# Context and key weights in two joined loads, a last down product in column halves, and new queue orders

## The edit

The host joins batch 0's transposed context and Wk into one array, `front`, with 376 + 512 columns for each of two halves of the contraction. Two loads bring it in: half 0 on the SP queue, half 1 on the ACT queue behind the exponential's table load, in place of four loads on two queues. Tiles move in the raw weight places to make room (Wv and batch 1's context into place 0), and the conditions of the first two expert loads change with them. The bank list and the queues of all four engines get a new order up to the first expert. The last expert's down product is computed in two halves of 128 columns in two banks; its bias adds and the last combine products are cut the same way.

```diff
     @block.sync
-        sp.dma_start(cT[0][:, 0, :], ctxT[0, :, 0, :]).then_inc(s_ctx_in[0], 16)
+        sp.dma_start(front_s[0], front[:, 0, :]).then_inc(s_front_in[0], 16)
         sp.dma_start(x_in[:], x).then_inc(s_x_in, 16)
-        sp.wait_ge(s_warm, 1)
-        sp.dma_start(cT[0][:, 1, :], ctxT[0, :, 1, :]).then_inc(s_ctx_in[1], 16)
-        sp.wait_ge(s_ctx_in[0], 16)
+        sp.wait_ge(s_front_in[0], 16)
         sp.dma_start(Wq_s[:], Wq).then_inc(s_q_in, 16)
         sp.wait_ge(s_x_in, 16)
-        sp.dma_start(cT[1][:], ctxT[1]).then_inc(s_ctx1_in, 16)
-        sp.wait_ge(s_ctx_in[1], 16)
+        sp.dma_start(cT[1][:], ctxT).then_inc(s_ctx1_in, 16)
+        sp.wait_ge(s_front_in[1], 16)
         sp.dma_start(w_s[WV][:], Wv).then_inc(s_v_in, 16)
         ...
-        sp.wait_ge(s_made, max(turn("q", 0, 0), turn("q", 0, 1), turn("k", 0, 3)))
-        for w in (WK, WV):
-            sp.wait_ge(s_w_lo[w], 1)
+        sp.wait_ge(s_made, max(turn("q", 0, 0), turn("q", 0, 1)))
+        sp.wait_ge(s_w_lo[WV], 1)
+        sp.wait_ge(s_c_lo[1], 1)
         load_expert(0)
...
     @block.tensor
         def first_keys(c, i):
             if i == 0:
-                pe.wait_ge(s_ctx_in[c], 16)
-                pe.wait_ge(s_k_in[c], 16)
+                pe.wait_ge(s_front_in[c], 16)
...
+        def down_last(half):
+            e = E - 1
+            pe.wait_ge(s_hid, E)
+            if half == 1:
+                for b in range(B):
+                    pe.wait_ge(s_eo[b], e)
+            for f in range(FC):
+                first = 2 * PIECE + f * D + half * (D // 2)
+                mm = pe.matmul(bank(DOWN_BANKS[1 - half])[:, 0:D // 2], hid[:, e % 2, f, :],
+                               wraw[:, e % RING, first:first + D // 2], start=f == 0, stop=f == FC - 1)
+            mm.then_inc(s_dn_t, 1)
+
+        def combine_last(b, half):
+            pe.wait_ge(s_eo[b], E + half)
+            k, cut = EP - 1, columns_of(half)
+            mm = pe.matmul(bank(OUT_BANKS[b], N)[:, cut], cmb[:, b, k, :], eo[:, b, k % 2, cut],
+                           start=False, stop=half == 1)
+            if half == 1:
+                mm.then_inc(s_cb[b], 1)
...
         first_keys(0, 2)
         first_keys(0, 3)
+        first_keys(1, 2)
         transpose_x()
-        first_keys(1, 2)
         first_keys(1, 3)
+        project_k(1)
         project_q(0)
-        project_k(2)
+        project_v(0, 1)
         scores(0, 0)
         scores(0, 1)
-        project_k(1)
+        project_v(1, 2)
+        project_k(0)
+        project_k(3)
         project_q(1)
-        project_k(0)
+        project_v(1, 1)
         scores(0, 2)
-        project_v(1, 1)
         scores(0, 3)
...
-        down(E - 1)
-        for b in range(B):
-            combine(b, EP - 1)
+        for half in range(2):
+            down_last(half)
+        for half in range(2):
+            for b in range(B):
+                combine_last(b, half)
...
     @block.scalar
-        act.dma_start(w_s[WK][:, 0, :], Wk[:, 0, :]).then_inc(s_k_in[0], 16)
         act.wait_ge(s_const, 1)
         act.activation(spare[:], minus_half[:, 0:1], ACT.Exp)
-        act.dma_start(w_s[WK][:, 1, :], Wk[:, 1, :]).then_inc(s_k_in[1], 16)
-        context_hi(0)
-        weight_hi(WK)
+        act.dma_start(front_s[1], front[:, 1, :]).then_inc(s_front_in[1], 16)
+        weight_hi(WK)
+        context_hi(0)
         move_keys(0, 0)
-        move_keys(0, 1)
         context_hi(1)
+        weight_hi(WV)
         move_x()
-        weight_hi(WV)
-        move_keys(0, 3)
+        move_keys(0, 2)
+        move_keys(1, 1)
         move_queries(0)
-        move_keys(1, 2)
+        move_values(0, 1)
         exps(0, 0)
-        move_queries(1)
+        move_values(1, 2)
         exps(0, 1)
...
     @block.vector
+        def outputs_last(half):
+            e, cut = E - 1, columns_of(half)
+            dve.wait_ge(s_dn_t, E + half)
+            dve.wait_ge(s_bd_row[e % RING], 16 * (e // RING + 1))
+            for b in range(B):
+                need(dve, s_cb[b], e // 2 - 1)
+                dve.tensor_tensor(eo_at(e, b)[:, cut], bank(DOWN_BANKS[1 - half])[rows_of(b), 0:D // 2],
+                                  bd_row[rows_of(b), e % RING, cut], ALU.add).then_inc(s_eo[b], 1)
...
+        weight_lo(WK)
+        move_keys(0, 1)
         context_lo(0)
-        weight_lo(WK)
         norm_x()
         context_lo(1)
-        move_keys(0, 2)
         weight_lo(WV)
+        move_keys(0, 3)
         embedding_statistics(0)
+        embedding_statistics(2)
         pair_max(0, 0)
-        embedding_statistics(2)
-        move_keys(1, 1)
+        embedding_statistics(4)
         pair_max(0, 1)
-        embedding_statistics(4)
+        embedding_statistics(6)
         pair_inv(0, 0)
-        embedding_statistics(6)
+        embedding_variance()
+        move_keys(1, 0)
...
```

More of the change, by code:

```diff
@@ L48, in raw, with xattn_soft_moe, build @@
     return ap.bitcast(F32)
-def xattn_soft_moe(nc, x, ctxT, Wq, Wk, Wv, Wo, rows, cols_in, slot_embeds, experts, bd, out):
+def xattn_soft_moe(nc, x, front, ctxT, Wq, Wv, Wo, rows, cols_in, slot_embeds, experts, bd, out):
     with ExitStack() as stack:
-        build(nc, stack, x, ctxT, Wq, Wk, Wv, Wo, rows, cols_in, slot_embeds, experts, bd, out)
-def build(nc, stack, x, ctxT, Wq, Wk, Wv, Wo, rows, cols_in, slot_embeds, experts, bd, out):
+        build(nc, stack, x, front, ctxT, Wq, Wv, Wo, rows, cols_in, slot_embeds, experts, bd, out)
+def build(nc, stack, x, front, ctxT, Wq, Wv, Wo, rows, cols_in, slot_embeds, experts, bd, out):
     def sem(name):
@@ L97, in build @@
     Wq_s = at("Wq_s", [P, DC, INNER], place(0))
-    w_s = [at(f"w{w}_raw", [P, DC, INNER], place(0) + 4096 * (w + 1)) for w in range(2)]
+    front_tiles = at("front", [P, DC, MP + INNER], place(2))
+    front_s = [front_tiles[:, c, :] for c in range(DC)]
+    w_s = [front_tiles[:, :, MP:], at("wv_raw", [P, DC, INNER], place(0) + 4096)[:]]
     se_in = at("se_in", [P, ST, D], place(1))
     Wo_s = at("Wo_s", [P, IC, D], place(1) + 8192)
-    cT = [at(f"ctxT{b}", [P, DC, MP], place(2) + b * DC * MP * 4) for b in range(B)]
-    xn = at("xn", [N, B, D], place(2) + 6016)
-    xT = at("xT", [P, DC, B * N], place(2) + 8064)
+    cT = [front_tiles[:, :, 0:MP], at("ctxT1", [P, DC, MP], place(0) + 8192)[:]]
+    xn = at("xn", [N, B, D], place(2) + 7104)
+    xT = at("xT", [P, DC, B * N], place(2) + 9152)
     probs = [at(f"probs{b}", [N, H, M], place(3 + b)) for b in range(B)]
@@ L152, in build @@
     s_ident, s_const, s_warm = sem("ident_ready"), sem("const_ready"), sem("warming_up")
-    s_ctx_in, s_k_in = [sem(f"ctx0_{c}_loaded") for c in range(DC)], [sem(f"Wk_{c}_loaded") for c in range(DC)]
+    s_front_in = [sem(f"front{c}_loaded") for c in range(DC)]
     s_ctx1_in = sem("ctx1_loaded")
@@ L244, in eo_at, with columns_of @@
         return eo[rows_of(e % 2), b, e // 2 % 2, :]
+    def columns_of(half):
+        return slice(half * (D // 2), half * (D // 2) + D // 2)
     def by_expert(ap):
@@ L280, in load_expert @@
             sp.dma_start(bd_row[:, e % RING, :], bd[e:e + 1, :].partition_broadcast(P)).then_inc(s_bd_row[e % RING], 16)
-        sp.wait_ge(s_made, max(turn("q", 0, 0), turn("q", 0, 1), turn("k", 0, 3)))
-        for w in (WK, WV):
-            sp.wait_ge(s_w_lo[w], 1)
+        sp.wait_ge(s_made, max(turn("q", 0, 0), turn("q", 0, 1)))
+        sp.wait_ge(s_w_lo[WV], 1)
+        sp.wait_ge(s_c_lo[1], 1)
         load_expert(0)
-        for b in range(B):
-            sp.wait_ge(s_c_lo[b], 1)
+        sp.wait_ge(s_made, turn("k", 0, 3))
+        sp.wait_ge(s_w_lo[WK], 1)
+        sp.wait_ge(s_c_lo[0], 1)
         load_expert(2)
@@ L543, in _ @@
         first_keys(0, 3)
+        first_keys(1, 2)
         transpose_x()
-        first_keys(1, 2)
         first_keys(1, 3)
+        project_k(1)
         project_q(0)
-        project_k(2)
+        project_v(0, 1)
         scores(0, 0)
         scores(0, 1)
-        project_k(1)
+        project_v(1, 2)
+        project_k(0)
+        project_k(3)
         project_q(1)
-        project_k(0)
+        project_v(1, 1)
         scores(0, 2)
-        project_v(1, 1)
         scores(0, 3)
-        project_v(0, 2)
-        project_v(1, 2)
+        project_v(0, 0)
+        transpose_probs(0, 1)
+        transpose_probs(0, 0)
+        transpose_probs(0, 2)
         scores(1, 0)
-        project_k(3)
+        transpose_embeddings(1)
+        project_k(2)
         scores(1, 1)
[L562 to L565, removed]
+        project_v(1, 0)
         scores(1, 2)
-        scores(1, 3)
-        project_v(1, 0)
         transpose_probs(0, 5)
[L570 to L574, removed]
         transpose_probs(0, 3)
         transpose_probs(0, 4)
-        transpose_embeddings(1)
+        project_v(0, 2)
+        scores(1, 3)
+        transpose_embeddings(0)
+        attend_values(0, 0)
+        transpose_probs(1, 2)
+        attend_values(0, 1)
+        transpose_probs(1, 0)
```

(127 more changed lines are left out.)

## The computation

```python
# ln: layer norm without gain; x (16,112,256), ctx_1024 (16,375,256), everything float32
xn = ln(x)
q, k, v = xn @ Wq, ctx @ Wk, ctx @ Wv            # 512 wide, 8 heads of 64
x = x + softmax(q @ k.T * 64**-0.5) @ v @ Wo + bo # per head
h = ln(ln(x)) * norm_g + norm_b  # h is what is routed and gathered
se = (ln(slot_embeds) * slot_g + slot_b) * scale  # 16 experts x 64 slots
logits = h @ se.T
dispatch = softmax(logits, over tokens)
combine  = softmax(logits, over all 1024 slots)
slots = dispatch.T @ h
eout = (gelu(slots @ Wg + bg) * (slots @ Wu + bu)) @ Wd + bd   # by expert
x = x + combine @ eout
```

## Where the time went without the edit

| | |
|---|---|
| time, median of 3 (lowest, highest) | 171.71 us (170.59, 173.34) |
| the profiled execution's own time, and its span | 170.84 us, 169.3 us |
| spans of the eight cores | 167.4 to 169.3 us |
| PE / DVE / ACT / POOL busy | 155.3 / 91.2 / 80.3 / 63.5 us |
| mean granted TensorE clock, core 0 | 0.996 |
| gate and up products (L493) | 60.0 us, 512 instructions, 275 ns each |
| exponentials of the scores (L681) | 9.0 us, 16 of 572 ns |
| maximum of two heads' scores (L886) | 7.4 us, 8 of 935 ns |
| first key products (L335) | 8.4 us, 16 instructions, 665 ns each |
| bias adds of the expert outputs (L1018) | 13.5 us, 32 of 421 ns |

### One profiled run, no edit

One profiled execution on the slowest core, in us unless ns is written; L12 is line 12 of the kernel. 1 busy time (PEld: TensorE's weight loads), 2 busy tenths in 40 slices (PEclk: granted clock), 3 DMA queues, 4 the chain that ended last, 5 costly groups with the idle time before them and its releaser, 6 DMA issues.

```text
span 169.3 us, 3666 instructions; the slowest of 8 cores (167.4 to 169.3 us)
## 1 busy us (share of the span) xinstructions
PE 155.3 (92%) x1151; PEld 134.2 (79%) x1151; DVE 91.2 (54%) x218; ACT 80.3 (47%) x198; POOL 63.5 (37%) x88
## 2 busy tenths in 40 slices
PE   2699969999999968989999999999999999999982
PEld 1257736568888967548999999999999999999960
DVE  0266196576326547882656534768366263653542
ACT  3066166356631467677462526454563446543300
POOL 1011046789711134394032055425534455245000
PEclk9999999999999999999999999999999999999998
DMA  4989857930078995000009789999989996870001
GB/s 100 243 244 208 270 178 229 286 133 2 4 221 257 335 263 136 4 2 0 2 4 308 243 294 348 312 292 303 337 309 277 265 317 203 307 328 8 0 0 56
DMA packets 6578, 32.28 MB, mean 191 GB/s; under 512 B 736, under 2 KB 3392, under 8 KB 4384
## 3 DMA queue, kind: packets, MB, share of 16 engines
q1 hardware_dynamic: 6272, 31.53, 59.5%
q10 hardware_dynamic: 288, 0.52, 0.9%
HBM read 31.82 MB, written 0.23 MB: 189 GB/s over the span
## 4 chain that ended last, share of the span: by engine, by line
PE 79%; DMA 11%; DVE 5%; issue 2%; ACT 1%; DVEq 0%; ACTq 0%; SPq 0%
PE banks L493 34%; PE banks L310 7%; PE banks L311 6%; PE banks L312 6%; DMA se_in<-in_slot_embeds 5%; PE banks L534 4%; DMA Wq_s<-in_Wq 4%; PE banks L448 3%; PE banks L403 3%; PE banks L476 3%; PE banks L416 3%; PE banks L370 3%; DMA ctxT<-in_ctxT 2%; PE banks L427 2%; PE banks L395 1%
## 5 line engine op out<-in xcount | busy, mean ns | idle before, releaser
L493 PE MATMUL banks<-slots,weights_raw 128*128 128x128 f32 x512 | 60.0, 275 | 0.3 <-issue 0.3
L493 PEld LDWEIGHTS banks<-slots,weights_raw 128*128 128x128 f32 x512 | 59.1, 192 | 1.3 <-issue 0.9
L1194 POOL TENSOR_TENSOR down_halves<-weights_raw,down_halves 128x512 fp32r<-128x512 f32 x30 | 37.6, 1275 | 50.5 <-ACT down_halves L642 50.5
L1004 DVE SCALAR_TENSOR_TENSOR hidden<-banks,col_in,gate 128x128 f32<-128x128 f32 x64 | 18.0, 345 | 24.7 <-PE banks L493 24.7
L728 ACT ACTIVATE gate<-banks,col_in 128x128 f32<-128x128 f32 x64 | 18.4, 368 | 13.1 <-PE banks L493 13.1
L642 ACT ACTIVATE hidden_hi<-hidden 128x512 fp32r<-128x512 f32 x15 | 9.4, 630 | 29.0 <-DVE hidden L1004 29.0
L310 PE MATMUL banks<-down_halves,hidden_hi 128*128 128x256 f32 x60 | 18.2, 303 | 0.0
L312 PE MATMUL banks<-down_halves,hidden_lo 128*128 128x256 f32 x60 | 16.9, 282 | 0.0
L311 PE MATMUL banks<-down_halves,hidden_hi 128*128 128x256 f32 x60 | 16.9, 282 | 0.0
L825 DVE TENSOR_TENSOR hidden_lo<-hidden,hidden_hi 128x512 fp32r<-128x512 f32 x15 | 10.4, 692 | 10.0 <-ACT hidden_hi L642 9.9
L642 ACT ACTIVATE down_halves<-weights_raw 128x1024 fp32r<-128x1024 f32 x15 | 15.7, 1044 | 0.0
(11 more groups left out here) (116 smaller groups left out, 218.7 us busy)
## 6 DMA issues: line engine op xcount, KB each, us to landing
weights_raw<-in_experts SPq DMA_DIRECT2D x16, 1536.0 KB, 9.8
bd_row<-in_bd SPq DMA_DIRECT2D x16, 128.0 KB, 10.3
se_in<-in_slot_embeds SPq DMA_DIRECT2D x1, 1024.0 KB, 8.8
w_raw<-in_Wk ACTq DMA_DIRECT2D x2, 256.0 KB, 4.7
Wq_s<-in_Wq SPq DMA_DIRECT2D x1, 512.0 KB, 6.6
w_raw<-in_Wv SPq DMA_DIRECT2D x1, 512.0 KB, 6.1
Wo_s<-in_Wo SPq DMA_DIRECT2D x1, 512.0 KB, 9.1
ctxT<-in_ctxT SPq DMA_DIRECT2D x2, 188.0 KB, 4.6
```

Of the source, the lines that this page charges most:

```text
L493: mm = pe.matmul(dst[:, f * R:f * R + R], wraw[:, e % RING, first:first + P], expert_slots(c, e), start=c == 0, stop=c == DC - 1)
L1004: done = dve.scalar_tensor_tensor(out=hid[:, e % 2, f, :], in0=bank(GATE_UP_BANKS[UP])[:, f * R:f * R + R], scalar=bias_of(e, UP, f), in1= ...
L1194: done = pool.tensor_tensor(wd[:, e % DOWN_RING, 1, part], source, raw(wd[:, e % DOWN_RING, 0, part]), ALU.subtract)
```

## On the chip

Change in run time: +1.8%.

The change made the kernel slower. It took 174.83 us (median of 6 executions, 173.81 to 175.48) beside 172.13 us for the kernel before in the same comparison (one of whose six executions took 194.4 us): a ratio of 1.0175, 95% interval 1.0135 to 1.0215. The forecast was 169.7 us, 167.8 to 171.8. (Executions of 190 us and more, in which the cores of one die ran far slower than the rest, and executions more than 1.5% above the fastest of their kernel are left out of every ratio and of the times and counts further down.)

The account below looks back on a forecast made before the run. TensorE was taken to bound the kernel, busy 155.3 of 169.3 us, so only idle stretches could be filled. Gains of 0.1 + 0.4 + 1.0 + 0.35 + 0.2 = about 2.0 us of 171.7 gave 169.7 us, range 167.8 to 171.8.

Parts of the forecast that it names:

- For the routing order I count 0.2 us: Routing stage, ahead of the first expert: the new order of products was counted as 0.2 us won.
- The 1.5 us wait for a key move: Front: PE's wait for VectorE, late behind the embedding statistics; two value products put before it should win 1.0 us.
- The half microsecond forecast to be left: Second query product: PE would still stall 0.5 us for a bank that ScalarE empties behind the first exponentials.
- Joined loads: nothing or 0.1 us: Front: the 0.4 us wait for the context's second half should go, Wk's first half may land 0.3 us later.
- 0.4 us won for the transposed x: Front: a key product put ahead of PE's 0.4 us wait for the transposed x should win all of it.
- Halved last product: 0.3 to 0.4 us won: End: first half's adds run under the second half's product, last adds and product half as wide; 0.3 to 0.4 us.
- The named way to the other side: Attention: more statistics ahead of the maximum make the second query product's stall 3 us, kernel about 172.5 us; no separate chance given.

## Afterwards

### Why the prediction was wrong

**The main cause.** The kernel became slower (ratio 1.0175) because two parts of the change that cost little or nothing apart, the new front and the new routing order, meet in the routing stage. VectorE's instruction that makes batch 1's row-maximum diagonal, which PE needs ahead of the first expert, takes 0.28 us by itself and did not finish while GpSimd's subtraction for the expert weights ran. With the full change it comes 1.14 us behind the start of a run of such subtractions of 1.25 us and ends only with the second one, 1.43 us later. PE waits 1.39 us instead of 0.52, with little work around it, and in the profiled execution TensorE's clock then fell to 1.2 GHz for a while on four of eight cores, which cost each of them 1.6 us more (88.49 against 86.87 us for the experts' stage). Over the six executions 28 of 48 core spans had a low clock, and the slowest core was one of them each time; with the old routing order it was 13 of 72. With GpSimd held until the diagonal was made, and nothing else changed, the diagonal took 0.28 us and the kernel 1.0022 of before; with batch 1's maxima transposed one product earlier, 1.0023; with the old routing order, 1.0032. The new routing order in the old kernel gave 0.9966. So the long wait is shown to be what the time hangs on. How much of the time the clock adds to it is read from the traces alone: with ten idle transposes in the wait the clock stayed up and the wait stayed long, and the kernel still took 1.0187 of before.

The Trainium skill, "SBUF — State Buffer", section "SBUF: two separate sides", says that VectorE, in some of its modes, and GpSimd share a port pair as an exclusive lock, which whoever starts first holds for the whole instruction. The runs agree: the diagonal ended 0.07 to 0.10 us behind the end of a subtraction in the kernel before, in the full change, and with the new routing alone, and with GpSimd held back it took 0.28 us. The Trainium skill's "TensorE: Matmul & The Clock Gate", section "HAM oscillation — how this bites in real kernels", says that a PE that waits between bursts of products is throttled again. The trace agrees: PE stood idle for 1.60 us (1.39 + 0.21) ahead of the first gate product, where it was 0.82 (0.52 + 0.30) before, and ten idle transposes in the same wait kept all eight cores of the profiled execution at full clock in that stage.

**"For the routing order I count 0.2 us" won.** This step failed, and it is the largest miss. The reordering wins 0.44 us behind the first gate product (87.31 to 86.87) and, with the full change, loses 1.19 ahead of it (18.49 to 19.68), and the clock, which stood in no term of the forecast, is lost on top. The timeline before had the warning: a diagonal of 1.34 us for 112 elements a lane, while its twin for batch 0 took 0.28 at 66.74 us, and GpSimd's 2.50 us beside it. An instruction that takes five times as long as its twin is a price to look into before its neighbours are moved.

**The 1.5 us wait for a key move, of which 1.0 was to be won.** This step failed too: it was read from core 0 alone. In the same execution the wait was there on cores 0 and 4 (1.5 and 1.3 us) and not on the other six, where PE's waits for the first loads came to 3.0 to 4.7 us, against 3.0 on core 0. One of the six, core 7, had a span of 169.1 us, only 0.2 less than core 0, so a gain on cores 0 and 4 alone could bring the metric no more than that. The first logits moved from 55.24 to 55.10 us on average and from 56.37 to 56.59 on the latest core. The half microsecond forecast to be left, at the second query product, did not come.

**Joined loads: nothing or 0.1 us, and 0.4 us won for the transposed x.** The first key product started earlier than counted (5.69 instead of 6.14 us on average over eight cores), but the 0.4 us for x were not won: x, in flight with twice 444 KB, landed 5.9 to 8.1 us after its issue over the eight cores, where it was 4.7 to 6.8, and the context of batch 1 is issued behind it. PE got waits of 0.3 to 1.3 us for the normalised x, up to 1.2 for the low half of the context and up to 0.9 for a key move, where core 0 had waited 0.4 us for x before. With the old routing and the new front the mean core was level with before (167.83 against 167.89 us) and the slowest 0.7 us later (170.17 against 169.49). With PE kept busy there no core stood below 0.992 in eleven executions, and yet the ratio was 1.0026. So the front's small loss, if it is one (the ratio of 1.0032 has an interval from 0.9987), belongs to the slowest core; whether the later x, the fixed order of waits on the queue, or the load sizes carry it was not tried.

**Halved last product: 0.3 to 0.4 us won.** Mechanism right, size nearly: from the start of the last down product to the first store's issue it went from 166.28 - 162.17 = 4.11 to 168.58 - 164.76 = 3.82 us, 0.3 won. At the end of the span 0.2 of it is left on average of the cores (7.27 to 7.10 us).

**The named way to the other side** was a stall of 3 us behind the embeddings' load, 172.5 us. The direction came true, the mechanism did not.

**What stays open.** VectorE's diagonal starts 0.47 us behind the maximum when both the new front and the new routing order are in, and 0.11 us when either is missing. Without these 0.36 us it would have started 0.78 us into GpSimd's run, as with the new routing alone, and ended with the first subtraction. The delay belongs to a place in VectorE's queue and not to the diagonal: in all six kernels with the new front, on all eight cores, it stands at the 188th entry of that queue (its waits counted). With the new routing order this entry is the diagonal; with the old one it is the copy of the spread maximum, which then starts 0.56 us instead of 0.20 behind VectorE's last work and costs nothing that shows. In the two kernels with the old front no instruction of VectorE shows such a delay. So the new front brought the delay, and the new routing order put the diagonal on it. What makes that place slow is not known; no row names a releaser. How much of the 1.4 percentage points between the full change (1.0175) and the one with the old routing (1.0032) is the wait and how much the clock is known from the traces: 0.9 us for the order (19.68 - 18.36 lost, 87.30 - 86.87 won back) and 1.6 us for the clock on a core that has it. It isn't known from the times: the kernel with the ten idle transposes, which kept the wait and in its profile no clock drop behind it, took 1.0187 of before, and in each of its four executions the slowest core had a low clock all the same, in the profiled one from a fall in the front.

### What to carry to other kernels

Read a wait on every core before it is priced: with eight cores and the slowest one as metric, a wait that only two of them have is worth no more than their lead over the rest (0.2 us here), and a change that spreads the cores can cost even when their mean stands still. Ahead of a reordering look for instructions that take several times as long as their twins, since a small shift decides how many of another engine's instructions they sit out. In a stage where PE has little to do, a longer wait can cost more through the clock than by itself: here 0.9 us by itself (1.39 against 0.52) and 1.6 us through the clock on a core that had the drop.

### What the runs showed of the hardware

- The diagonal's length goes by when it starts within GpSimd's run of 1.25 us subtractions. Starting 0.65 us into the run (maxima first) and 0.78 (new routing alone) it ended at 1.35; starting at 1.14 (full change) and 1.23 (before) it ended at 2.57. Between 0.78 and 1.14, a start 0.36 us later cost 1.22 us.
- The clock's fall is not the same for cores that run the same queues. All eight cores of the full change had the same 1.60 us of idle PE ahead of the first gate product, and cores 1, 2, 4, 6 and 7 had PE busy for the same 4.40 of 6.00 us between 72 and 78 us; the clock fell on 0, 1, 6 and 7 and not on 2, 3, 4 and 5.
- One entry of VectorE's queue, the 188th, started about 0.36 us late in all six kernels with the new front, on all 48 cores, whichever instruction stood there: the diagonal 0.47 instead of 0.11 us behind its maximum, or the copy behind it 0.56 instead of 0.20.
- In the six profiles with joined loads one core of each pair (0 and 1, 2 and 3, 4 and 5, 6 and 7) started its keys at 4.5 to 5.3 us and the other at 5.7 to 7.1 us, in all 24 pairs; which of the two is early changes. In the two profiles with the old front the pairs lay 0.4 to 2.2 us apart as well. The Trainium skill, "HBM Reference", section "Specifications (TRN2)", says that the two cores of a pair share a memory domain's bandwidth; the pattern agrees, and no run here tried a core by itself.
